# Two PSUM slots for score tiles and three for the pre-pass, in place of three and two

### What does this kernel compute?

```python
content = jnp.einsum('bshd,bthd->bhst', q + u_bias, k)
pos_score = jnp.einsum('bshd,thd->bhst', q + v_bias, pos)
pos_score = rel_shift(pos_score)
score = (content + pos_score) / jnp.sqrt(jnp.float32(D))
attn = jax.nn.softmax(score, axis=-1)
ctx = jnp.einsum('bhst,bthd->bshd', attn, v).reshape(B, S, D)
```

### Which lines change?

Score tiles take turns in two banks, pre-pass tiles in three. The indices, the initial credits of the semaphores and the waits that rest on them follow. Nothing is computed otherwise, and the order of each engine's work stays.

```diff
--- before.py
+++ after.py
@@ -524,8 +524,8 @@
         part_max, nm, nmh = sb("part_max", [P, STEPS]), sb("nm", [P, NT]), sb("nmh", [NT, P], F16)
         osb = sb("osb", [P, NH, S])
         sums, cx = sb("sums", [P, S]), sb("cx", [P, S])
-        score = [bank(f"score{i}") for i in range(3)]
-        pre = [bank(f"pre{i}") for i in range(2)]
+        score = [bank(f"score{i}") for i in range(2)]
+        pre = [bank(f"pre{i}") for i in range(3)]
         shared = [bank(f"shared{i}") for i in range(2)]
         o_bank = bank("o_bank")
         s_clear, s_ahead = sem("cleared"), sem("unit_ahead")
@@ -545,7 +545,7 @@
 
             k, t = n // NT, n % NT
             lo, hi = k * CH, (k + 1) * CH
-            out = score[n % 3]
+            out = score[n % 2]
             pe.wait_ge(s_exp, u * STEPS + n + 1)
             if n == 0:
                 pe.wait_ge(s_guard, 32 * (u + 1))
@@ -566,7 +566,7 @@
 
         def values(pe, q, p, u):
 
-            pe.wait_ge(s_exp, u * STEPS + TC * (q + 1) + 3)
+            pe.wait_ge(s_exp, u * STEPS + TC * (q + 1) + 2)
             if q % 3 == 0:
                 pe.wait_ge(s_evac, u * NC + q // 3 + 1)
             for i in range(TC):
@@ -606,7 +606,7 @@
 
             t, k = m // NC, m % NC
             lo, hi = k * CH, (k + 1) * CH
-            out = pre[PLACE[m] % 2]
+            out = pre[PLACE[m] % 3]
             pe.wait_ge(s_max, v * STEPS + PLACE[m] + 1)
             below, above = xh[p][0:GUARD0, t * P + 1:t * P + P + 1], xh[p][0:GUARD0, t * P + 2:t * P + P + 2]
             a, b = max(lo, min(hi, t * P)), max(lo, min(hi, t * P + P))
@@ -754,7 +754,7 @@
 
             @block.scalar
             def _(act):
-                act.sem_inc(s_exp, 3)
+                act.sem_inc(s_exp, 2)
                 act.sem_inc(s_cxfree, 1)
                 act.sem_inc(s_evac, 1)
                 act.wait_ge(s_clear, 3)
@@ -784,7 +784,7 @@
                             act.wait_ge(s_score, u * STEPS + n + 1)
                             if n % TC == 0:
                                 act.wait_ge(s_pv, u * GROUPS + n // TC + 1)
-                            act.activation(pt[:, (4 * ((GROUPS * p + n // TC) % 2)) + n % TC, :], score[n % 3][:, :],
+                            act.activation(pt[:, (4 * ((GROUPS * p + n // TC) % 2)) + n % TC, :], score[n % 2][:, :],
                                            ACT.Exp).then_inc(s_exp, 1)
 
                 def batch_end(b):
@@ -810,7 +810,7 @@
                         ins = dve.memset(w[q][:, :], 0.0)
                     ins.then_inc(s_clear, 1)
                 dve.sem_inc(s_sread, 1)
-                dve.sem_inc(s_max, 2)
+                dve.sem_inc(s_max, 3)
                 dve.wait_ge(g.s_tables, 16 * 5)
 
                 def step(ch, kind, n, q, v, use, head):
@@ -840,9 +840,9 @@
                         dve.sem_inc(s_dt, 1)
                     elif kind == "PRE":
                         dve.wait_ge(s_pre, v * STEPS + PLACE[n] + 1)
-                        dve.tensor_reduce(part_max[:, n:n + 1], pre[PLACE[n] % 2][:, :], AX.X, ALU.max).then_inc(s_max, 1)
+                        dve.tensor_reduce(part_max[:, n:n + 1], pre[PLACE[n] % 3][:, :], AX.X, ALU.max).then_inc(s_max, 1)
                     elif kind == "NM":
-                        dve.wait_ge(s_max, v * STEPS + STEPS + 2)
+                        dve.wait_ge(s_max, v * STEPS + STEPS + 3)
                         dve.tensor_reduce(nm[:, :], part_max[:, :].rearrange("p (t k) -> p t k", k=NC), AX.X,
                                           ALU.max, negate=True).then_inc(s_nm, 1)
                     elif kind == "GUARD":
```

### What does the profiler show before the change?

How to read it: one execution, slowest core, us unless ns; L and a number is a source line. 1 busy time by engine, 2 the same in 40 slices (tenths; PEclk the granted TensorE clock), 3 DMA queues, 4 the chain that set the end, 5 groups by cost and what they waited for, 6 DMA issues and landing times. The chain is left out here.

```text
span 4497.8 us, 95970 instructions
## 1 busy us (share of the span) xinstructions
PE 3988.8 (89%) x32578; PEld 2283.2 (51%) x32579; DVE 2794.7 (62%) x5042; ACT 1994.7 (44%) x3485; POOL 804.9 (18%) x832
## 2 busy tenths in 40 slices
PE   5749999999999999999999999999999999750598
PEld 3425554555455545554555455545554555440497
DVE  6746666666666666666666666666666666680244
ACT  1314444445444445444444444545544554320354
POOL 1211111111111111111111111111111111117444
PEclk8759999999999999999999999999999999865799
DMA  3530000000000000000000000010001001265321
GB/s 115 167 112 26 24 22 27 23 22 21 28 21 22 21 28 21 21 21 28 21 22 21 28 21 22 21 28 21 22 21 28 21 21 29 94 221 161 99 83 52
DMA packets 140176, 205.44 MB, mean 46 GB/s; under 512 B 34240, under 2 KB 100127, under 8 KB 138636
## 3 DMA queue, kind: packets, MB, share of 16 engines
q1 hardware_dynamic: 129884, 171.70, 13.1%
q0 software_dynamic: 9808, 27.37, 1.7%
HBM read 128.96 MB, written 85.95 MB: 48 GB/s over the span
## 5 line engine op out<-in xcount | busy, mean ns | idle before, releaser
L787 ACT ACTIVATE pt<-score 128x512 f32<-128x512 f32 x2304 | 1371.8, 597 | 1520.0 <-PE score L564 1488.3
L564 PE MATMUL score<-xh,kt 128*128 128x512 f16 (+9 forms) x7552 | 1818.4, 297 | 65.7 <-DMA xh<-nmh 35.9
L843 DVE TENSOR_REDUCE part_max<-pre 128x1 f32<-128x512 f32 x2340 | 1538.7, 688 | 428.4 <-PE pre L627 341.6
L564 PE MATMUL score<-xl,kt 128*128 128x512 f16 (+9 forms) x3776 | 1108.1, 296 | 0.0
L564 PEld LDWEIGHTS score<-xh,kt 128*128 128x128 f16 x7552 | 714.6, 97 | 602.9 <-ACT pt L787 119.8
L627 PE MATMUL pre<-kt,xh 126*128 126x512 f16 (+10 forms) x4355 | 875.6, 284 | 6.8 <-DVE part_max L843 5.6
L880 POOL TENSOR_TENSOR dgl<-dt,dgh 128x387 f16<-128x387 f32 x260 | 239.8, 922 | 2051.7 <-ACT dgh L770 2051.7
L574 PE MATMUL o_bank<-pt,vo 128*32 128x512 f32 x4608 | 606.5, 609 | 0.0
L627 PEld LDWEIGHTS pre<-kt,xh 126*128 126x128 f16 (+1 forms) x4355 | 375.2, 106 | 455.3 <-DVE part_max L843 265.6
L564 PEld LDWEIGHTS score<-xl,kt 128*128 128x128 f16 x3776 | 369.7, 98 | 218.6 <-issue 27.1
L820 DVE SCALAR_TENSOR_TENSOR ta<-shared,rb,rot 128x512 f32<-128x512 f32 x195 | 146.4, 751 | 457.4 <-PE shared L584 437.9
(11 more groups left out here) (196 smaller groups left out, 4019.0 us busy)
## 6 DMA issues: line engine op xcount, KB each, us to landing
kt<-k_parts SPq DMA_DIRECT2D x195, 96.0 KB, 3.0
routed_rows<-in_blank SPq DMA_DIRECT2D x64, 225.8 KB, 3.1
ex_rows<-routed_rows SPq DMA_DIRECT2D x56, 258.0 KB, 2.8
vo<-v_rows SPq DMA_DIRECT2D x65, 192.0 KB, 2.4
v_rows<-vals SPq DMA_DIRECT2D x8, 1536.0 KB
q<-q_parts SPq DMA_DIRECT2D x66, 96.0 KB, 2.0
xh<-q_parts SPq DMA_DIRECT2D x130, 48.0 KB, 2.9
xl<-q_parts SPq DMA_DIRECT2D x130, 48.0 KB, 2.5
```

Source lines behind the costliest of these rows:

```text
L564: ins = pe.matmul(out[:, x - lo:y - lo], w, r, start=(i == 0), stop=(i == len(passes) - 1))
L787: act.activation(pt[:, (4 * ((GROUPS * p + n // TC) % 2)) + n % TC, :], score[n % 3][:, :], ACT.Exp).then_inc(s_exp, 1)
L843: dve.tensor_reduce(part_max[:, n:n + 1], pre[PLACE[n] % 2][:, :], AX.X, ALU.max).then_inc(s_max, 1)
```

### What were the times without the change?

| what | before |
|---|---|
| median of 3 runs | 4494.72 us |
| profiled execution, its span | 4499.49 us, 4497.8 us |
| busy: TensorE matmuls, weight loads | 89%, 51% |
| busy: VectorE, ScalarE, GpSimd | 62%, 44%, 18% |
| TensorE busy from 520 to 3600 us | 2993.52 of 3080 us |
| granted clock there | 0.99 |

### What did the forecast say?

It took the issue of TensorE to bound the attention stage. Stalls of 0.7 us a head, times 64 heads 44 us, with a little more for weight loads no longer hidden, led to 4540 us, range 4513 to 4570.

### Faster or slower?

The edit hardly moved the run time (+0.23%).

The changed kernel takes 4507.23 us, the median of 12 runs (4504.02 to 4512.67), against 4495.71 us for 12 runs of the kernel before. The ratio is 1.0023, 95% interval [1.0015, 1.0031]: slower by about a quarter of a per cent, some 11 us, where 44 us were forecast.

What follows compares the result with a forecast made beforehand.

Steps and rivals of the forecast that it cites:

- the attention stage is TensorE's: Attention stage: bound by TensorE's issue, plain score passes and pre-pass matmuls starting 0.21 to 0.22 us apart.
- the waits for the maxima were shadows: Pre-pass weight loads: 280 waits for VectorE's maxima, 0.8 us each, lie hidden behind running matmuls.
- the reckoning at tiles 3 and 7: Score tiles: slot free after 1.08 us, 0.87 us covered without filler; stalls 0.21 us at tile 7, some 0.08 at tile 3.
- the stalls at tiles 24 and 29: ScalarE's copies before exps 22 and 27 delay them, stalling TensorE about 0.26 us at tile 24, 0.14 at tile 29.
- 5 us at most: Third pre-pass slot: gain bounded, as pre-pass matmuls were idle for VectorE only 5.6 us in the whole run.
- little more: Attention heads: a small unsized addition to the 44 us, for weight loads no longer hidden.

### Why was the prediction right in kind and wrong in size?

**The main cause.** With two slots for score tiles, TensorE waits at tiles 3 and 7 of every head (one of the 64 units of 36 score tiles) until the exp of two tiles earlier has freed the bank: an ordinary head grows from 52.63 to 52.94 us, 0.31 us times 64 heads, about 20 us. With two other matmuls moved between tiles 6 and 7, in a kernel with three score slots and in one with two, the wait at tile 7 is gone: the heads last 53.73 and 53.81 us, 0.08 apart (both are longer by a new wait that the move makes in both). A kernel with two score slots and two pre-pass slots measured 4520.08 us beside 4499.06 us for the kernel before (ratio 1.0045 [1.0031, 1.0058]). The third pre-pass slot gives back 6 to 10 us by the medians: given to the first head's preparation alone, it took the kernel before from 4499.06 to 4493.44 us (0.9989 [0.998, 0.9998]), and the ratios 1.0023 and 1.0045 with and without it stand 0.22% apart, 10 us. 20 less 6 to 10 is 10 to 14, around the 11.5 us measured. What it gives back lies for the most part before the loop; how much of that is the slot's and how much the clock's is the subject of the last section.

**Right: that the attention stage is TensorE's, and that the waits for the maxima were shadows.** The forecast read 280 waits of weight loads for VectorE's maxima as hidden behind running matmuls. Of the two kernels with two score slots, the one with two pre-pass slots has 216.9 us of them from 500 to 3600 us and the one with three, the changed kernel, 186.8; yet heads are no more than 0.02 us shorter for it (52.96 and 52.94 us), about 1 us in all.

**Right: the reckoning at tiles 3 and 7.** A slot was said to be free 1.08 us after the start of a tile's last matmul (0.42 until the exp starts, 0.60 for it, 0.06 to signal, an estimate) against 0.87 us of work to cover it. Tile 7 started 1.08 us after tile 5's last matmul, which bears out the 0.06 too. The stalls were forecast at 0.08 and 0.21 us; they measured 0.08 and 0.22.

**Wrong: the stalls at tiles 24 and 29, 0.40 of the forecast 0.70 us a head.** This is the step that put the forecast out of its range. It queued ScalarE's operations end to end: a copy of 0.52 us ahead of the exp of tile 22, and the copy of the context ahead of that of tile 27, were added in full to the way of the exp behind them. They overlap. The changed kernel's timeline around exp 22 and around the context copy before exp 27:

```profile
1972.58 0.60 ACT L787 ACTIVATE pt<-score 128x512 f32<-128x512 f32 x1 [1.83 <-PE score L564]
...
1973.03 0.38 PE L564 MATMUL score<-xh,kt 128*128 128x512 f16 x1
...
1973.07 0.52 ACT L770 ACTIVATE dgh<-dt 128x387 f16<-128x387 f32 x1
...
1973.49 0.59 ACT L787 ACTIVATE pt<-score 128x512 f32<-128x512 f32 x1
...
1974.13 0.10 PEld L564 LDWEIGHTS score<-xh,kt 128*128 128x128 f16 x1 [0.34 <-ACT pt L787]
...
1978.27 0.60 ACT L787 ACTIVATE pt<-score 128x512 f32<-128x512 f32 x1 [0.27 <-PE score L564]
...
1978.76 0.59 ACT L781 ACTIVATE osb<-o_bank 128x512 f32 x1
...
1979.24 0.61 ACT L787 ACTIVATE pt<-score 128x512 f32<-128x512 f32 x1
```

An operation shown with 0.60 us lets the next start after 0.49 (1973.07 - 1972.58), one shown with 0.52 after 0.42 (1973.49 - 1973.07). Exp 22 thus starts 0.04 us late (1973.49, where its tile's last matmul at 1973.03 and the usual 0.42 make 1973.45); end to end it would be 0.25 (1972.58 + 0.60 + 0.52). By the medians of the exps' starts tile 24 loses 0.03 us in place of 0.26, and tile 29 nothing in place of 0.14. The same could be read before the change, 0.49 us from the start of an exp to that of the copy behind it:

```profile
2010.71 0.60 ACT L787 ACTIVATE pt<-score 128x512 f32<-128x512 f32 x1 [1.31 <-PE score L564]
2011.20 0.52 ACT L770 ACTIVATE dgh<-dt 128x387 f16<-128x387 f32 x1
```

The Trainium skill, page "ScalarE: Activation LUTs", section "What ACT_TABLE_LOAD costs", says that activations back to back overlap by about 93 ns; the trace agrees, with 0.10 to 0.11 us.

**Wrong in its reason: "5 us at most" for the third pre-pass slot.** The bound came from 5.6 us for which TensorE's matmuls of the pre-pass were idle. They do lie in the first head's preparation, but there the time goes by the round of a slot: VectorE waits for TensorE's matmul and TensorE for VectorE's maximum in turn, and TensorE's idle time bounds nothing. With two slots the last 21 maxima take 14.74 us from the start of the first to that of the last, 0.74 each; with three they follow each other without a gap every 0.60 us, 11.97 in all. All 36 take 31.20 us in place of 37.65 (for the clock's part see the last section). The size, 6 to 10 us, came out near the bound by luck. And the sum that gave 4540 us left this return out: 4494.72 and 44 are 4539 already.

**The stated range** began at 4513 us, above the measured 4507.23, since it was built around 44 us a run for stalls of which 25 (0.39 x 64) were never there, and took nothing off for the third pre-pass slot. The "little more" for weight loads that are no longer hidden doesn't show: the 0.31 us of a head are the 0.08, 0.22 and 0.03 at tiles 3, 7 and 24, less 0.02 that tile 16 gains.

### What carries over to other kernels?

For a ring of two buffers, list for each tile what the producer does between the end of tile n-2 and the start of tile n, and compare it with the consumer's start, its duration and the signal: only the places with too little between them pay, here two of 36 in an ordinary head. Queue the consumer's operations by the distance of their starts in the trace, not by their durations. A buffer that is worth nothing in the loop can still pay where the loop's other work is absent, here with TensorE's clock at its lower level; and a filler that is moved to cover one wait must be followed to whoever uses its result next.

### What did the runs show that was not expected?

The granted clock in the first head's preparation differs between the kernels. From the first to the last of the 36 maxima, in windows of the trace (us, busy us of each engine, then the clock's share; 0.50 is 1.2 GHz throughout), before:

```profile
295.10:332.90 37.80, 30.25 (x151) 15.84 (x151) 28.75 (x45) 2.59 (x5) 3.67 (x4) 0.50 0.00 1
318.90:332.80 13.90, 12.46 (x49) 4.64 (x49) 12.71 (x20) 0.00 (x0) 0.62 (x1) 0.50 0.00 0
```

and after, in whole, and for the stretch among its last maxima in which the clock was at the lower level:

```profile
292.40:323.70 31.30, 24.25 (x150) 13.95 (x150) 26.62 (x45) 2.59 (x5) 3.67 (x4) 0.67 0.00 1
314.80:321.50 6.70, 6.58 (x29) 2.80 (x30) 6.70 (x12) 0.00 (x0) 0.00 (x0) 0.50 0.00 0
```

So the closed row of maxima isn't the clock's doing: at 0.50 VectorE is busy 6.70 of 6.70 us with three slots, and 12.71 of 13.90 with two. From the start of the 16th maximum to that of the 36th it is 11.97 us after and 14.74 before, 2.8 us less.

But two slots fall short only at the lower level, as far as the traces show it, in one run and over five maxima. The kernel before with two matmuls moved in the plan of its loop has the same preparation of the first head, with two slots, and there the clock fell in the middle of the row. First a window of the trace ahead of the fall and one that begins just before it, then TensorE's matmuls for the maxima (those at 320.85 and 321.46 lie ahead of the fall):

```profile
318.86:321.30 2.44, 1.24 (x5) 0.37 (x5) 2.44 (x4) 0.47 (x1) 0.92 (x1) 1.00 0.00 0
321.30:333.20 11.90, 10.16 (x44) 4.21 (x44) 10.51 (x18) 0.00 (x0) 0.00 (x0) 0.52 0.00 0
```

```profile
320.85 0.39 PE L627 MATMUL pre<-kt,xh 126*128 126x512 f16 x1 [0.18 <-DVE part_max L843]
321.46 0.39 PE L627 MATMUL pre<-kt,xh 126*128 126x512 f16 x1 [0.22 <-DVE part_max L843]
322.06 1.21 PE L627 MATMUL pre<-kt,xh 126*128 126x512 f16 x2 [0.20 <-DVE part_max L843]
323.45 1.21 PE L627 MATMUL pre<-kt,xh 126*128 126x512 f16 x2 [0.18 <-DVE part_max L843]
```

At 1.00 the matmuls start every 0.60 to 0.61 us and the maxima every 0.60 to 0.64, as with three slots; at the lower level a pair takes 1.39 us, 0.70 each.

Up to the 16th maximum the clock differs from run to run, so that slot and clock can be told apart only roughly. All six profiles have the same preparation but for the number of slots:

| slots in the first head's preparation | 1st to 16th maximum, us (clock) | 16th to 36th, us |
|---|---|---|
| two: the kernel before | 22.90 (0.50) | 14.74 |
| two: two score slots as well | 21.19 (0.62) | 14.74 |
| two: the kernel before with the two matmuls moved | 22.33 (0.54) | 14.34 |
| three: the changed kernel | 19.23 (0.65) | 11.97 |
| three: the changed kernel with the two matmuls moved | 20.15 (0.58) | 11.97 |
| three: for the first head alone | 16.19 (1.00) | 11.97 |

From the 16th maximum on the third slot is worth 2.4 to 2.8 us, against two slots at a clock of 0.50 to 0.60. Ahead of it, at a clock of 0.58 to 0.65, it is worth 1 to 2 us, an estimate from the rows of 0.58, 0.62 and 0.65; with three slots the clock alone makes up to 4 us (16.19 against 20.15). So the slot itself accounts for some 4 us of the 6 to 10 that the medians give it. Whether the third slot also raises the clock, and what else the medians hold, stays open: profiles of kernels with the same loop, the kernel before and the one with the third slot for the first head alone, are 3.6 us apart in the loop (3527.7 and 3531.3 us from its first exp to its last).
